# First attention of a four-layer network: head pairs on 64 zero-padded rows each, value products ahead of scores, value projection first

**Profile.** The page is one execution under the profiler, slowest core; times in us unless marked ns, Lnnn a source line. Parts: engine busy times, 40 slices in busy tenths (PEclk is TensorE's granted clock), DMA queues, the critical chain, the costliest instruction groups (busy, mean ns, idle before and its releaser), DMA issues. The chain is left out here.

```text
span 3328.2 us, 44464 instructions
## 1 busy us (share of the span) xinstructions
PE 2744.8 (82%) x14581; PEld 1582.8 (48%) x14581; DVE 1670.8 (50%) x3341; ACT 1217.0 (37%) x1930; POOL 1104.1 (33%) x678
## 2 busy tenths in 40 slices
PE   5688888874899746359999769699999999999697
PEld 3233333332666526335555458445555555555444
DVE  3655555512666432245666455556666666666311
ACT  1244444430667412114443223144434444344321
POOL 2000000001444321326666510155555555555300
PEclk7555555556778869769999979799999999999899
DMA  1100010003111027300000000000000000000100
GB/s 37 22 10 11 11 15 5 1 5 114 40 28 29 8 62 209 107 11 2 2 2 1 2 20 20 14 3 2 1 3 1 2 1 1 3 1 1 37 0 13
DMA packets 75905, 71.40 MB, mean 21 GB/s; under 512 B 19932, under 2 KB 63398, under 8 KB 75798
## 3 DMA queue, kind: packets, MB, share of 16 engines
q1 hardware_dynamic: 62054, 51.81, 6.0%
q0 software_dynamic: 4336, 10.44, 1.1%
q10 hardware_dynamic: 9408, 7.74, 0.8%
HBM read 46.24 MB, written 16.78 MB: 19 GB/s over the span
## 5 line engine op out<-in xcount | busy, mean ns | idle before, releaser
L1104 POOL TENSOR_TENSOR L_attn_prob_sum<-L_attn_prob_sum,L_attn_probs 128x1024 f32<-128x1024 f32 x288 | 683.1, 2372 | 268.9 <-ACT L_attn_probs L1330 264.8
L1330 ACT ACTIVATE L_attn_probs<-L_attn_scores 128x1024 f32<-128x1024 f32 x384 | 393.3, 1024 | 624.9 <-PE L_attn_scores L1165 621.7
L1384 DVE TENSOR_REDUCE L_attn_part_max<-L_attn_work 128x1 f32<-128x512 f32 x768 | 521.1, 691 | 193.1 <-PE L_attn_work L1145 188.6
L787 DVE TENSOR_REDUCE L_attn_part_max<-L_attn_slots 128x2 f32<-128x1024 f32 x256 | 302.0, 1219 | 268.6 <-PE L_attn_slots L654 268.6
L1182 PE MATMUL L_attn_outs<-L_attn_probs,L_attn_values 128*64 128x512 f32 x1536 | 414.7, 619 | 0.0
L741 ACT ACTIVATE L_attn_probs<-L_attn_slots 128x1024 f32<-128x1024 f32 x256 | 261.0, 1024 | 366.3 <-PE L_attn_slots L668 366.3
L1145 PE MATMUL L_attn_work<-L_attn_keys,L_attn_queries 128*128 128x512 f32 x768 | 346.6, 455 | 41.1 <-DVE L_attn_queries L1378 27.0
L1162 PE MATMUL L_attn_scores<-L_attn_queries,L_attn_keys 128*128 128x512 f32 x768 | 348.1, 453 | 7.0 <-DMA L_attn_queries_b<-L_attn_max_rows 6.4
L205 POOL MEMSET L_norm_power<- 128x16 f32 x8 | 0.9, 112 | 947.1 <-POOLq L80 734.9
L1165 PE MATMUL L_attn_scores<-L_attn_queries_b,L_attn_keys_b 65*128 65x512 f32 x768 | 306.8, 400 | 0.0
L1145 PEld LDWEIGHTS L_attn_work<-L_attn_keys,L_attn_queries 128*128 128x128 f32 x768 | 147.6, 193 | 293.7 <-DVE L_attn_part_max L1384 201.5
(11 more groups left out here) (305 smaller groups left out, 4187.9 us busy)
## 6 DMA issues: line engine op xcount, KB each, us to landing
L_experts_up<-L_ffn_routed_gate_w SPq DMA_DIRECT2D x48, 128.0 KB
L_experts_up<-L_ffn_routed_up_w SPq DMA_DIRECT2D x48, 128.0 KB
L_experts_down<-L_ffn_routed_down_w SPq DMA_DIRECT2D x48, 128.0 KB
L_attn_keys<-L_stack_k SPq DMA_DIRECT2D x32, 128.0 KB
L_attn_queries<-L_stack_q SPq DMA_DIRECT2D x32, 128.0 KB
L_sorted_x<-L_router_zeros SPq DMA_DIRECT2D x1, 3072.0 KB
L_experts_x_tile<-L_sorted_x ACTq DMA_DIRECT2D x48, 64.0 KB, 2.4
L_sorted_y<-L_experts_y_tile POOLq DMA_DIRECT2D x48, 64.0 KB, 2.1
```

The lines of the kernel that those rows point to most:

```text
L787: nc.vector.tensor_reduce(part_max[n % 2][:, i, :], slots[:, max_place(step) % RING, :, :], AX.X, ALU.max).then_inc(maxed, 1)
L1104: nc.gpsimd.tensor_tensor(prob_sum[b][:, :], probs[:, 0, :] if k == 1 else prob_sum[b][:, :], probs[:, k, :], ALU.add).then_inc(probs_adde ...
L1330: nc.scalar.activation(probs[:, k, :], scores[:, k % 2, :], ACT.Exp, scale=scale).then_inc(exp_done, 1)
L1384: nc.vector.tensor_reduce(part_max[:, k // 2, k % 2:k % 2 + 1], work[:, bank, :], AX.X, ALU.max).then_inc(work_drained, 1)
```

**Old kernel.**

| what | value |
|---|---|
| device time, median of 3 | 3335.03 us |
| profiled execution, its time | 3329.72 us |
| its span | 3328.2 us |
| mean granted TensorE clock over the span | 0.822 |
| TensorE busy | 2744.8 us (82%) |
| VectorE busy | 1670.8 us (50%) |
| ScalarE busy | 1217.0 us (37%) |
| GpSimd busy | 1104.1 us (33%) |
| first scores and maxima to last of L0_attn | 87.0 us to about 704 us |

**Task.**

```python
B, T, C = x.shape                     # 2, 1024, 128
H, Dh = 16, 8
qkv = (x @ W_qkv + b_qkv).reshape(B, T, 3, H, Dh).transpose(2, 0, 3, 1, 4)
q, k, v = (qkv[0], qkv[1], qkv[2])
...
q = q * cos + rotate_half(q) * sin
k = k * cos + rotate_half(k) * sin
attn = jax.nn.softmax(jnp.einsum('bhqd,bhkd->bhqk', q, k) * scale, axis=-1)
out = jnp.einsum('bhqk,bhkd->bhqd', attn, v)
out = out.transpose(0, 2, 1, 3).reshape(B, T, C)
return out @ W_out + b_out
```

**Change tried.** The operand tile of a job now holds two heads instead of four: one on rows 0 to 63, one on rows 64 to 127. Of each 64 rows 24 hold the terms as before, one row is the row of ones (keys) or of negated maxima (queries), and the others are zero; both kinds of product read all 64 rows. The blank tiles are made in the first stage, by ScalarE (keys) and VectorE (queries), instead of by GpSimd at the start of the second. Four buffers stand in place of three, operands are loaded by job, and when a query buffer is used again its row of maxima is first overwritten with zeros. The value products of slots two pairs back now stand ahead of a score slot instead of behind it. The value projection stands ahead of the projections of queries and keys, without the product of one row, and VectorE adds the bias from a broadcast tile as it copies.

```diff
+OPERAND_BUFS = 4
+KEY_TILES = 1
+MAX_ROW = 24
+
+
+class PairHeads:
 
     def __init__(self, st):
         self.parts = {n: st.sb(n, [P, TOKENS], F32R) for n in ("qh", "ql", "kh", "kl")}
         self.values = st.sb("values", [P, TILES, H8, 32])
+        self.keys = [[st.sb(f"keys{k}_{x}", [P, SEQ], F32R) for x in range(KEY_TILES)] for k in range(OPERAND_BUFS)]
+        self.queries = [st.sb(f"queries{k}", [P, SEQ], F32R) for k in range(OPERAND_BUFS)]
 
 
...
-        rot_ps = st.ps("rot_ps", [P, 4, HALF])
+        rot_ps = st.ps("rot_ps", [P, 2, HALF])
+        v_ps = st.ps("v_ps", [P, 2, HALF])
+        v_bias = st.sb("v_bias", [P, C])
+        own_row = st.sb("own_row", [P, KEY_TILES])
...
-            sp.dma_start(b_row[:, :], bias[2 * C:3 * C].rearrange("(a c) -> a c", a=1)).then_inc(loaded, 16)
...
+            pe.wait_ge(v_loaded, 16 * 2)
+            for t in range(TILES):
+                c = t // 4
+                if c >= 2:
+                    pe.wait_ge(v_added, c - 1)
+                nc.tensor.matmul(v_ps[:, c % 2, (t % 4) * P:(t % 4 + 1) * P], per.x_cols[:, t * P:(t + 1) * P], w[:, 2, :],
+                                 start=True, stop=True).then_inc(v_done, 1)
             pe.wait_ge(loaded, 16 * n_loads)
...
-            pe.wait_ge(flat_ready, len(steps))
-            for t in range(TILES):
-                at = acc_ps[:, t // 4, (t % 4) * P:(t % 4 + 1) * P]
-                nc.tensor.matmul(at, per.ones_row[:, :], b_row[:, :], start=True, stop=False)
-                nc.tensor.matmul(at, per.x_cols[:, t * P:(t + 1) * P], w[:, 2, :],
-                                 start=False, stop=True).then_inc(v_done, 1)
...
+            act.wait_ge(row_made, 1)
+            for x in range(KEY_TILES):
+                for k in range(OPERAND_BUFS):
+                    nc.scalar.activation(heads.keys[k][x][:, :], own_row[:, x:x + 1].to_broadcast([P, SEQ]),
+                                         ACT.Copy).then_inc(blank, 1)
...
-            act.wait_ge(values_set, 2)
-            for c in range(CHUNKS):
-                act.wait_ge(v_done, 4 * c + 4)
-                nc.scalar.activation(heads.values[:, 4 * c:4 * c + 4, :, 0:D8],
-                                     acc_ps[:, c, :].rearrange("p (t h d) -> p t h d", t=4, d=D8),
-                                     ACT.Copy).then_inc(v_copied, 1)
...
+            nc.vector.tensor_tensor(own_row[:, :], per.ident[:, MAX_ROW:MAX_ROW + 1],
+                                    per.ident[:, MAX_ROW + 64:MAX_ROW + 65], ALU.add).then_inc(row_made, 1)
+            for k in range(OPERAND_BUFS):
+                nc.vector.memset(heads.queries[k][:, :].bitcast(F32), 0.0).then_inc(blank, 1)
+            dve.wait_ge(v_loaded, 16 * 2)
+            dve.wait_ge(values_set, 2)
+            for c in range(CHUNKS):
+                dve.wait_ge(v_done, 4 * c + 4)
+                nc.vector.tensor_tensor(heads.values[:, 4 * c:4 * c + 4, :, 0:D8],
+                                        v_ps[:, c % 2, :].rearrange("p (t h d) -> p t h d", t=4, d=D8),
+                                        v_bias[:, :].rearrange("p (h d) -> p h d", d=D8).unsqueeze(1)
+                                        .to_broadcast([P, 4, H8, D8]), ALU.add).then_inc(v_added, 1)
...
-    BUFS, RING, P_RING = 3, 3, 4
-    TERMS = 3 * D8
-    MAX_ROW = TERMS
+    BUFS, RING, P_RING = OPERAND_BUFS, 3, 4
     LAG = SLOTS + 6
     N = JOBS * SLOTS
-    TURN_AT, SAVE_AT, ROWS_AT = 3, 2, 5
+    TURN_AT, SAVE_AT, ROWS_AT = 3, 1, 5
     with Stage(nc, name) as st:
-        keys = [st.sb(f"keys{k}", [P, SEQ], F32R) for k in range(BUFS)]
-        queries = [st.sb(f"queries{k}", [P, SEQ], F32R) for k in range(BUFS)]
+        keys, queries = heads.keys, heads.queries
...
-        def job_heads(n):
-
-            return [(e, 32 * (2 * (n % 2) + e)) for e in range(2)]
-
-        def load_operand(eng, q, tile, terms):
-
-            b, g = divmod(q, QUADS // BATCH)
+        def product(out, e, stationary, moving):
+
+            rows = slice(64 * e, 64 * e + 64)
+            return nc.tensor.matmul(out, stationary[rows, :], moving[rows, :], start=True, stop=True)
+
+        def keys_of(n, e):
+
+            return keys[n % BUFS][0]
+
+        def load_head(eng, n, e, into, terms, landed):
+
+            b, p = divmod(n, PAIRS)
             cols = slice(b * SEQ, (b + 1) * SEQ)
-            for r in range(4):
-                for i, term in enumerate(terms):
-                    c = 32 * g + D8 * r
-                    eng.dma_start(tile[32 * r + i * D8:32 * r + (i + 1) * D8, :].bitcast(F32),
-                                  heads.parts[term][c:c + D8, cols].bitcast(F32)).then_inc(operands_in[q % BUFS], 16)
-
-        KEY_TERMS, QUERY_TERMS = ("kh", "kh", "kl"), ("qh", "ql", "qh")
+            c = (2 * p + e) * D8
+            for i, term in enumerate(terms):
+                eng.dma_start(into[64 * e + i * D8:64 * e + (i + 1) * D8, :].bitcast(F32),
+                              heads.parts[term][c:c + D8, cols].bitcast(F32)).then_inc(landed, 16)
+
+        def load_keys(eng, n, e, landed):
+
+            load_head(eng, n, e, keys_of(n, e), ("kh", "kh", "kl"), landed)
+
+        def load_queries(eng, n, e, landed):
+
+            load_head(eng, n, e, queries[n % BUFS], ("qh", "ql", "qh"), landed)
...
+            def operands(n):
+
+                k = n % BUFS
+                if n >= BUFS:
+                    sp.wait_ge(scores_filled, SLOTS * (n - BUFS + 1))
+                    for e in range(2):
+                        at = 64 * e + MAX_ROW
+                        sp.dma_start(queries[k][at:at + 1, :].bitcast(F32),
+                                     keys[k][0][MAX_ROW + 1:MAX_ROW + 2, :].bitcast(F32)).then_inc(operands_in[k], 16)
+                for e in range(2):
+                    load_keys(sp, n, e, operands_in[k])
+                    if n:
+                        load_queries(sp, n, e, operands_in[k])
...
+            for n in range(BUFS):
+                operands(n)
             for n in range(JOBS):
                 max_rows_of(n)
-                if n % 2 == 0 and n >= 2 and n // 2 + 2 < QUADS:
-                    operands(n // 2 + 2)
-
-        @block.gpsimd
-        def _(pool):
-            for x in keys + queries:
-                nc.gpsimd.memset(x[:, :].bitcast(F32), 1.0).then_inc(ones_set, 1)
+                if n >= 1 and n + BUFS - 1 < JOBS:
+                    operands(n + BUFS - 1)
 
         @block.tensor
         def _(pe):
             def max_slot(m):
...
+                for e in range(2):
+                    last = product(slots[:, max_place(m) % RING, e, :], e, queries[k][:, j * P:(j + 1) * P],
+                                   keys_of(n, e)[:, h * HALF:(h + 1) * HALF])
...
-                for e, r in job_heads(n):
-                    last = nc.tensor.matmul(slots[:, score_place(s) % RING, e, :],
-                                            keys[k][r:r + MAX_ROW + 1, j * P:(j + 1) * P],
-                                            queries[k][r:r + MAX_ROW + 1, h * HALF:(h + 1) * HALF],
-                                            start=True, stop=True)
+                for e in range(2):
+                    last = product(slots[:, score_place(s) % RING, e, :], e, keys_of(n, e)[:, j * P:(j + 1) * P],
+                                   queries[k][:, h * HALF:(h + 1) * HALF])
...
                 s = step - LAG
                 if s >= 0:
+                    if s % 2 == 0 and s >= 4:
+                        value_products(s // 2 - 2)
                     score_slot(s)
-                    if s % 2 and s >= 3:
-                        value_products(s // 2 - 1)
...
```

More of the change, by code:

```diff
@@ L416, in _ @@
                 nc.vector.tensor_tensor(low, value, high.bitcast(F32), ALU.subtract).then_inc(low_ready, 1)
-class QuadHeads:
+OPERAND_BUFS = 4
+KEY_TILES = 1
+MAX_ROW = 24
+class PairHeads:
     def __init__(self, st):
@@ L439, in roped_qkv_stage @@
         b_cols = st.sb("b_cols", [P, 2])
-        b_row = st.sb("b_row", [1, C])
         rot = st.sb("rot", [P, P])
@@ L447, in roped_qkv_stage @@
         high_ready, low_ready = st.sem("high_ready"), st.sem("low_ready")
-        v_done, v_copied, values_set = st.sem("v_done"), st.sem("v_copied"), st.sem("values_set")
-        n_loads = 7
+        v_done, v_added, values_set = st.sem("v_done"), st.sem("v_added"), st.sem("values_set")
+        v_loaded, row_made, blank = st.sem("v_loaded"), st.sem("row_made"), st.sem("blank")
+        n_loads = 5
         steps = [(x, c) for x in range(2) for c in range(CHUNKS)]
@@ L454, in _ @@
         def _(sp):
-            sp.dma_start(w[:, :, :], w_in.rearrange("i (a o) -> i a o", a=3)).then_inc(loaded, 16)
+            sp.dma_start(w[:, :, :], w_in.rearrange("i (a o) -> i a o", a=3)).then_inc(v_loaded, 16)
+            sp.dma_start(v_bias[:, :], bias[2 * C:3 * C].rearrange("(a c) -> a c", a=1).partition_broadcast(P)
+                         ).then_inc(v_loaded, 16)
             for x in range(2):
```

(63 more changed lines are left out.)

**Forecast.** The prediction took TensorE at half clock to bound the kernel from 120 to 680 us. Steady slots, end and start summed as 3335 - 204 - 8 - 20 = 3103 us; it predicted 3105 us, range 3055 to 3240.

**Effect.** New time over old: 0.9311, so faster.

The changed kernel takes 3111.68 us (median of 4 runs, 3088.93 to 3116.95), against 3333.12 us for the kernel before on the same chip. The ratio is 0.9311, with a 95% interval of 0.9246 to 0.9376: some 221 us less.

What follows compares the result with a forecast made beforehand.

Steps and rivals of the forecast that it cites:

- the low clock isn't idleness: First attention, 120 to 680 us: TensorE, busy 469 of 560 us at clock 0.54, isn't slowed by idling.
- 64 rows for each head bring the clock near 1.00: First attention: clock goes by how much of the array works; two heads on 64 rows, zeros included, lift 0.54 near 1.00.
- a slot would take 1.45 us: First attention's score slots: 2.30 us falls to 1.45 us, with VectorE's 1.22 us binding, plus ring handovers and small job work.
- 240 slots would give 204 us: First attention: some 240 score slots save 0.85 us each, 204 us less.
- TensorE's 1.92 us a slot to 0.96 us: First attention: TensorE's busy time per score slot falls from 1.92 us to about 0.96 us near full clock.
- The scores behind the last maximum: End of the first attention: the 22 slots there give perhaps 8 us more.
- the rows alone do this: First attention's score slots: 64 rows per head, zeros included, give the 204 us; no gain listed for value-product order.
- its case for the other side: First attention: zero rows don't count, clock stays 0.54, value products add 0.15 us wait a slot; ends at 3350 us.
- The start, 20 us: Before steady scoring: earlier value projection, no blanks behind it, fewer loads awaited; 25 us less some 5 us for fills and bias.
- The sum: Whole kernel: 3335 - 204 - 8 - 20 = 3103 us, predicted as 3105 us.

**Why the prediction was right in its sum, and where its steps were off.**

The forecast was 3105 us and the kernel takes 3111.68 us. The main cause was named rightly: TensorE runs the first attention at full clock instead of half, because the zero rows are read. The granted clock of the steady part went from 0.54 to 1.00, and with it a slot (128x512 scores for each of two heads) from 2.30 us to 1.53 us. With the products cut back to the 24 and 25 rows that hold terms, and all else as changed, it was 0.50 for all but some 34 us of the stage in the traced execution, and the kernel took 3254.28 us. Where the value products also stood in their old place, it took 3313.62 us with 24 rows (0.9902 of the kernel before) and 3142.95 us with 64 (0.9424).

Point by point:

- **That the low clock isn't idleness.** Right. The prediction read this from a stretch with TensorE busy all the time at 0.50, half of its products on one row. With 24 rows and the new order TensorE was busy 171.77 of 180 us at 0.50, while on 64 rows it was busy 294.39 of 360 us and had 1.00. The Trainium skill, TensorE: Matmul & The Clock Gate, Part 1, says that the clock is set by how busy the engine has been. By busy time alone the kernel with 24 rows should have had the higher clock, so here the measurement decides: with busy time as the profile counts it, that sentence doesn't order these two kernels.
- **That 64 rows for each head bring the clock near 1.00.** Right for the steady part, but not for the whole stage, which the prediction didn't set apart. While only the maxima were computed, on the same 128 rows, the clock was 0.50 (63 to 80 us, TensorE busy 12.07 of 17 us). It rose at 101 us, when scores and value products had joined. The low clock cost nothing there, since VectorE set the pace: it was busy 16.70 of the 17 us, and its first 16 reductions took 18.19 us before and after, at 0.50 in both.
- **That a slot would take 1.45 us, limited by VectorE's 1.22 us, and 240 slots would give 204 us.** The gain was sized too large, and VectorE isn't alone in setting the pace. The prediction halved TensorE's 1.92 us a slot to 0.96 us. It measured 1.24 us (243.89 us for 196 slots), as long as VectorE's reduction, since at the doubled clock a lone pair of score products took 0.50 us instead of 0.80 us and sixteen value products 1.07 us instead of 1.94 us. A slot takes 1.53 us, VectorE still idles 0.26 us for each, and the steady part gave 183.6 us. The scores behind the last maximum gave 15.6 us instead of 8.
- **That the rows alone do this.** This step failed. The prediction gave the order of the value products no gain, and in its case for the other side it let that order cost 0.15 us more waiting a slot. The order saves that much: at full clock a slot takes 1.53 us with the new order and 1.69 us with the old one, so the rows alone bring 2.30 us down to 1.69 us only. Taken back alone, the order costs 31 us (3142.95 us against 3111.68 us). Of the saving, 0.1 us shows between two blocks of value products (two slots take 3.05 us instead of 3.26 us, and at half clock, on 24 rows, 4.50 us instead of 4.70 us); how each handover in the ring of three places makes it up wasn't taken apart.
- **The start, 20 us.** Too small: the first exponential starts 29.7 us earlier, 24.5 us of it at the first product. The 5.2 us that were overlooked came from SyncE's queue. The first row of maxima was ready at 110.95 us and stood behind operand loads until 116.21 us; now it goes out 0.03 us after it is ready, with 42 loads ahead of it in the queue instead of 60. With rows and order both undone, the kernel was 33 us faster than before (ratio 0.9902).
- **The sum.** 183.6 + 15.6 + 29.7 us are 228.9 us in the first attention, close to the 232 us of the forecast. The span fell by only 213.7 us, as the second layer's window attention took 296 us at a clock of 0.73 where it had taken 276 us at 0.82. That stage's code is the same, and in traces of other variants it had 0.75 to 0.80, and the prediction had no term for it. Its own errors within the first attention (20 us too much for the steady part, 10 us too little for the start and 8 us for the end) nearly cancelled, and the steady part came that close only with the help of the order that had been given no gain. So that the total came within 7 us is partly luck.

**What to carry to other kernels.**

Where TensorE is busy nearly all the time and yet has a granted clock near 0.50, look at how many rows its products read: here zero rows cost no time at a given clock and lifted it to 1.00, which was worth 119 to 159 us of 3335. Whether it takes a number of rows or a second strip of 32 isn't shown; 33 rows for each head held it too, in one execution and from 176 us on. Ask next what binds at the doubled speed, as the gain ends there: TensorE's own 1.24 us a slot, VectorE's 1.22 us and the handovers left 1.53 us of 2.30, not half. A transfer that the critical path needs once a job shouldn't share a queue with prefetches at the start, where here it stood for 5.3 us.

**What the runs showed of the hardware that was not expected.**

In the kernel before, the clock rose right behind the four 128x128 transposes by which TensorE turns a job's outputs. These started at 167.99, 205.40 and 242.82 us, and so on. Stretches of it around the first:

```profile
core 0: us, PE busy (x) PEld busy (x) DVE busy (x) ACT busy (x) POOL busy (x), PEclk, DMA share, GB/s
...
166.00:168.00 2.00, 2.00 (x19) 0.61 (x17) 0.48 (x1) 1.02 (x1) 0.00 (x0) 0.50 0.00 0
168.00:170.00 2.00, 1.86 (x14) 1.08 (x10) 0.34 (x1) 0.30 (x1) 0.00 (x0) 0.69 0.00 0
170.00:172.00 2.00, 1.06 (x14) 0.60 (x18) 1.97 (x5) 1.25 (x2) 0.00 (x0) 1.00 0.00 0
172.00:174.00 2.00, 1.42 (x16) 0.48 (x6) 1.57 (x2) 1.04 (x2) 0.00 (x0) 0.66 0.00 0
174.00:178.00 4.00, 3.72 (x24) 1.71 (x24) 1.84 (x4) 1.51 (x2) 0.00 (x0) 0.50 0.02 4
```

It reached 1.00 and fell back within about 4 us, and did the same at each of the next 13 jobs, up to the one at 655.63 us. That is where the mean of 0.54 comes from. The Trainium skill, TensorE: Matmul & The Clock Gate, Part 4, says that the full clock doesn't engage for the transpose mode. This trace doesn't agree, or not for transposes among other products: each rise came within 2 us of the start of such a block, and in the changed kernel the transposes themselves ran at full clock, 0.27 us each where they took 0.42 us at half. But not each block brought a rise: with rows and order undone the first four blocks (138.20 to 255.43 us) had none, and the next ten had; with 24 rows and the new order only two of the sixteen had one, 3.5 us after their start.

What happened after a rise went with the rows, and on 24 rows with the order. With 24 rows and the old order the clock fell back after 4 us, with 24 rows and the new order after 17 us. With 33 rows (risen at 175 us, behind the transposes of 172.29 us), with the scores alone on 64 (at 182 us, behind those of 178.28 us) and with 64 it stayed to the end of the stage. With 64 rows it rose without them, at 101 us (97 us with the old order), when the first block was still over 20 us away. So the same program text can run at either clock for some time, and the variant with 24 rows and the new order shows the widest range of times, 3206 to 3271 us, at mean clocks from 0.853 down to 0.822. That transposes trigger the rise is an inference from their times; no run took them away.
